# A four-stage network on one core: the first attention's weighing matmuls, operand stacking and loop form are rewritten, and the last stage transposes h in 32 bits

## What was changed

In the first attention a value tile of 32 columns per head now also has columns of ones, so that one matmul gives values and sums; the four groups' heads j are weighed together (4 steps per batch instead of 8), and two steps share one half of the accumulator. GpSimd picks the valid rows with constant columns and adds the halves. q and k parts are written to a DRAM scratch as one block and read back as stacked operands by five transfers, into three buffers; mask rows come from DRAM too. The sums travel through DRAM to a 128x32 layout for the reciprocal, and back through DRAM, repeated to 128x256. All 16 batches are unrolled, normalising and the rounding of the last stage's weights move to GpSimd, and the mixture's weights are staged after that rounding, because one of the rounded weights lies in their buffer. In the last stage the quantised h stays in 32 bits with the rounding constant still added; the copy after the transpose takes it off.

```diff
-            def weigh(b, tile, c):
...
-                for k in range(2):
-                    g, j = group_and_place(tile, k)
-                    nc.tensor.matmul(pv[32 * g:32 * g + 32, 0:D], vst[b.parity][:, c, GH * g + j, :],
-                                     probs[tile % 2][:, k, c, :], **flags)
-                for k in range(2):
-                    g, j = group_and_place(tile, k)
-                    row = 32 * ((g + 2) % GROUPS)
-                    last = nc.tensor.matmul(pv[row:row + 32, D:2 * D], sum_cols[:, j, :],
-                                            probs[tile % 2][:, k, c, :], **flags)
+            def weigh(b, j):
+
+                if j == 0:
+                    wait(pe, s["vst_ready"], 2 * b + 2)
+                    wait(pe, s["evac_done"], b)
+                wait(pe, s["exp_done"], 8 * b + 2 * j + 2)
+                half = j // 2
+                for c in range(2):
+                    for g in range(GROUPS):
+                        last = nc.tensor.matmul(pv[32 * g:32 * g + 32, half * D:(half + 1) * D], vst[b % 2][:, c, GH * g + j, :],
+                                                probs[(2 * j + g // 2) % 4][:, g % 2, c, :],
+                                                start=j % 2 == 0 and c == 0, stop=j % 2 == 1 and c == 1)
+                last.then_inc(s["pv_done"], 1)
...
+    PASS1 = 4, 5, 5, 2
...
+            for b in range(B):
+                n = b + 1
                 done = 0
+                for j in range(GH):
+                    count = PASS1[j] if n < B else 0
+                    pass2(b, 2 * j)
+                    pass2(b, 2 * j + 1)
+                    for k in range(count):
+                        pass1(n, done)
+                        done += 1
+                        if k == 1 and j == 0:
+                            project_v(n)
+                        if k == 1 and j == 2 and b + 3 < B:
+                            project_qk(b + 3)
...
+                    if j > 0:
+                        weigh(b, j - 1)
+                if n < B:
+                    transpose_max(n)
+                weigh(b, 3)
```

```diff
+            def store_qk(n):
+
+                wait(sp, s["hi_done"], 2 * n + 2)
+                wait(sp, s["lo_done"], 2 * n + 2)
+                sp.dma_start(qk_dram.ap()[n].rearrange("i p q t -> p i (q t)"),
+                             split[n % 2][:].rearrange("p i q t -> p i (q t)").bitcast(F32)).then_inc(s["store_in"], 16)
+
+            def load_qk(n):
+                buffer, landed = n % 3, s["kq_in"]
+                wait(sp, landed, 16 * KQ_DMAS * n)
+                wait(sp, s["p2_ready"], 8 * (n - 2))
...
+                wait(sp, s["store_in"], 16 * (n + 1))
+                sp.dma_start(qst[buffer][0:96, :, :].bitcast(F32),
+                             bass.AP(qk_dram, 2 * n * P * 3 * D, [[D, 96], [32 * 3 * D, GROUPS], [1, D]])).then_inc(landed, 16)
+                for j in range(GH):
+                    sp.dma_start(kst[buffer][24 * j:24 * j + 24, :, j, :].bitcast(F32),
+                                 bass.AP(qk_dram, (2 * n + 1) * P * 3 * D + 24 * j * D,
+                                         [[D, 24], [32 * 3 * D, GROUPS], [1, D]])).then_inc(landed, 16)
...
+            for b in range(B + 2):
+                if 0 < b and b + 2 < B:
+                    store_qk(b + 2)
+                if b >= 2:
+                    store_inverse(b - 2)
+                if 1 <= b <= B:
+                    store_pv(b - 1)
+                if b >= 2:
+                    repeat_inverse(b - 2)
+                if 0 < b and b + 2 < B:
+                    load_qk(b + 2)
+                if b >= 2:
+                    load_inverse(b - 2)
+                if 1 <= b <= B:
+                    move_sums(b - 1)
+                    load_sums(b - 1)
+
+            wait(sp, s["bit_chain"], 2 + 9)
             for j in range(M_STAGES):
                 sp.dma_start(shared["stage"][:, W_COLS * j:W_COLS * (j + 1)], shared["mix_dram"][j]).then_inc(shared["mix_staged"][j], 16)
```

```diff
             def inverse(b):
-                wait(dve, s["evac_done"], 3 * b.number + 3)
-                nc.vector.reciprocal(rinv[:], sums[:]).then_inc(s["rin_done"], 1)
+                wait(dve, s["sums_in"], 16 * (b + 1))
+                nc.vector.reciprocal(sums[b % 2][:], sums[b % 2][:]).then_inc(s["rc_done"], 1)
...
+            def choose(b):
+
+                wait(pool, s["evac_done"], b + 1)
+                wait(pool, s["fin_done"], 2 * b)
+                settle()
+                nc.gpsimd.tensor_scalar(part[:], pvs[b % 2][:, 1, :], cst[:, 18:19], 1.0,
+                                        ALU.mult, ALU.mult).then_inc(s["chosen"], 1)
...
+            def finish(b):
+                wait(pool, s["rinv_in"], 16 * (b + 1))
+                wait(pool, s["chosen"], 3 * b + 3)
+                settle()
+                nc.gpsimd.tensor_tensor(outs[:], outs[:], rinv[b % 2][:], ALU.mult).then_inc(s["fin_done"], 1)
...
-            def stack_k(b):
...
-                for j in range(2):
-                    nc.vector.tensor_scalar(kst[b.parity][:, :, j, :], krep[b.parity][:].bitcast(F32), cst[:, C_SEL + j:C_SEL + j + 1],
-                                            None, ALU.mult).then_inc(s["kst_dve"], 1)
```

```diff
-    hq = [sb(f"hq{i}", [P, FF], BF16) for i in range(2)]
+    hq = [sb(f"hq{i}", [P, FF]) for i in range(2)]
...
-    h_tr = ps("h_tr", FF, BF16)
+    h_tr = ps("h_tr", FF)
...
             def quantise(b):
                 wait(dve, s["h_chain"], 4 * b.number + 4)
-                wait(dve, s["hq_done"], b.number)
-                nc.vector.tensor_scalar(hs[:], h[b.parity][:], hr[:, b.parity:b.parity + 1], col(hqs, b),
-                                        ALU.mult, ALU.mult).then_inc(s["hs_done"], 1)
-                wait(dve, s["hs_done"], b.number + 1)
                 wait(dve, s["ht_ready"], b.number - 1)
-                nc.vector.tensor_scalar(hq[b.parity][:], hs[:], ROUND, ROUND, ALU.add, ALU.subtract).then_inc(s["hq_done"], 1)
+                nc.vector.tensor_scalar(hq[b.parity][:], h[b.parity][:], col(hqs, b), ROUND,
+                                        ALU.mult, ALU.add).then_inc(s["hq_done"], 1)
...
-                    last = nc.tensor.transpose(h_tr[:, c * P:(c + 1) * P], hq[b.parity][:, c * P:(c + 1) * P], ident[:])
+                    last = nc.tensor.transpose(h_tr[:, c * P:(c + 1) * P], hq[b.parity][:, c * P:(c + 1) * P], ident_f[:])
...
-                nc.scalar.activation(hq_t[b.parity][:], h_tr[:], ACT.Copy).then_inc(s["ht_read"], 1)
+                nc.scalar.activation(hq_t[b.parity][:], h_tr[:], ACT.Identity, bias=unmagic[:, 0:1]).then_inc(s["ht_read"], 1)
```

More of the change, by code:

```diff
@@ L132, in attention0 @@
     misc = ps("a_misc", 512)
[L134 to L147, removed]
+    names = """set_done weights_in stats_done rstd_done zero_done const_done mrow_in mstore_in consts_in gate_done
+        xn_ready qk_psum full_done hi_done lo_done v_psum vt_ready vst_ready p1_ready mx_done mt_ready shift_done
+        p2_ready exp_done pv_done evac_done rc_done chosen fin_done bit_in bit_sums bit_mean bit_chain
+        store_in kq_in pv_out sums_out sums_in inv_out rep_out rinv_in""".split()
+    s = {n: sem(n) for n in names}
+    load_in = [sem(f"load_in{i}") for i in range(4)]
+    LOADS = ((0, 1), (1, 4), (4, 8), (8, 16))
+    group_of = [i for i, (a, z) in enumerate(LOADS) for _ in range(a, z)]
+    KQ_DMAS = 7
+    PASS1 = 4, 5, 5, 2
     with nc.Block() as block:
@@ L168, in distribute_k @@
[L168 to L176, removed]
@@ new lines, in store_pv, with move_sums @@
+            def store_pv(b):
+                wait(sp, s["evac_done"], b + 1)
+                sp.dma_start(pv_dram.ap()[b].rearrange("p h t -> p (h t)"),
+                             pvs[b % 2][:].rearrange("p h t -> p (h t)")).then_inc(s["pv_out"], 16)
+            def move_sums(b):
+                wait(sp, s["pv_out"], 16 * (b + 1))
+                for half in range(2):
+                    sp.dma_start(bass.AP(sum_dram, b * HEADS0 * D + 2 * half * D, [[4 * D, GROUPS], [D, 2], [1, D]]),
+                                 bass.AP(pv_dram, b * P * 2 * D + 16 * (1 - half) * 2 * D + half * D,
+                                         [[32 * 2 * D, GROUPS], [8 * 2 * D, 2], [1, D]])).then_inc(s["sums_out"], 16)
@@ new lines, in load_inverse @@
+            def load_inverse(b):
+                wait(sp, s["rep_out"], 16 * (b + 1))
+                wait(sp, s["rinv_in"], 16 * b)
+                wait(sp, s["fin_done"], 2 * (b - 1))
+                sp.dma_start(rinv[b % 2][:], rep_dram.ap()[b]).then_inc(s["rinv_in"], 16)
+            load_x(0)
+            load_ctx(0)
+            load_mask(0)
+            sp.dma_start(mask_in, mask.rearrange("b o t -> (b o) t")).then_inc(s["mrow_in"], 16)
+            for dst, src in ((w_sb[:, 2, :], wv), (bv_row[:].unsqueeze(1), bv.partition_broadcast(P)),
+                             (mask_col[:], shared["mask_col_dram"]), (ident[:], shared["ident_dram"]),
```

(290 more changed lines are left out.)

468 lines of the change are left out of this document (202 added, 266 removed).

## The computation

```python
# block 1, for each of 16 batches: target = layernorm(x) , source = ctx, both 128 x 256
q = Wq @ target + bq;  k = Wk @ source + bk;  v = Wv @ source + bv      # 128 x 256
q, k, v = (a.reshape(16 heads, 8, 256) for a in (q, k, v))
dot = einsum('hdt,hds->hts', q, k) / sqrt(8)
dot = mask * dot - (1 - mask) * 1e6                # mask[t] * mask[s]
amap = softmax(dot, axis=-1) * mask
x = x + tanh(g_xattn[0]) * einsum('hts,hds->hdt', amap, v).reshape(128, 256)
...
# block 4: xq, hq are rounded to 8-bit steps after an rms norm, weights to -1, 0, 1
h = silu(xq @ w_gate.T) * (xq @ w_up.T)            # 128 x 1024 per batch
hn = h * rsqrt(mean(h * h) + 1e-6)
scale = 127 / max(abs(hn), 1e-5)
hq = round(hn * scale) / scale
x = x + tanh(g_ffn[1]) * (hq @ w_down.T)
```

## The kernel as it stood

| | us |
|---|---|
| median of three runs | 1336.9 (1336.8 to 1338.87) |
| the profiled execution | 1339.33 |
| its span | 1337.4 |
| TensorE busy in the span | 1178.4 (88%) |
| VectorE busy | 942.9 (71%) |
| ScalarE busy | 588.4 (44%) |
| GpSimd busy | 325.1 (24%) |

### One profiled run, no edit

The page is one execution under the profiler, slowest core; times in us unless marked ns, Lnnn a source line. Parts: engine busy times, 40 slices in busy tenths (PEclk is TensorE's granted clock), DMA queues, the critical chain, the costliest instruction groups (busy, mean ns, idle before and its releaser), DMA issues. The chain is left out here.

```text
span 1337.4 us, 23237 instructions
## 1 busy us (share of the span) xinstructions
PE 1178.4 (88%) x7422; PEld 829.5 (62%) x7422; DVE 942.9 (71%) x1786; ACT 588.4 (44%) x905; POOL 325.1 (24%) x469
## 2 busy tenths in 40 slices
PE   3799999999985899999999857999999999995676
PEld 1344444444443677777778646888888888884343
DVE  5788888887875665555554456778777877876896
ACT  3354545454543452233322244444545444553664
POOL 4123232323201000000000023334334434431751
PEclk9999999999986899999999978999999999999887
DMA  7111111111201211000000030000000000000000
GB/s 252 43 36 49 38 48 37 48 36 48 80 1 34 83 48 48 1 1 0 0 0 0 4 119 4 10 4 5 8 4 4 4 8 4 0 1 1 9 24 32
DMA packets 33478, 39.26 MB, mean 29 GB/s; under 512 B 8560, under 2 KB 29424, under 8 KB 32880
## 3 DMA queue, kind: packets, MB, share of 16 engines
q1 hardware_dynamic: 33424, 38.57, 9.4%
HBM read 24.64 MB, written 2.10 MB: 20 GB/s over the span
## 5 line engine op out<-in xcount | busy, mean ns | idle before, releaser
L553 ACT ACTIVATE a_probs<-a_p 128x1024 f32<-128x1024 f32 x128 | 130.9, 1023 | 179.9 <-PE a_p L263 179.9
L419 DVE TENSOR_REDUCE a_mx<-a_p 128x2 f32<-128x512 f32 x256 | 170.2, 684 | 44.2 <-PE a_p L244 43.7
L1673 POOL TENSOR_SCALAR c_ms<-c_ssq 128x4 f32<-128x4 f32 x80 | 16.4, 205 | 588.0 <-DVE c_ssq L1424 588.0
L279 PE MATMUL a_pv<-a_probs,a_vst 128*32 128x256 f32 x1024 | 155.0, 394 | 0.8 <-issue 0.7
L284 PE MATMUL a_pv<-a_probs,a_sum_cols 128*32 128x256 f32 x1024 | 155.0, 394 | 0.0
L244 PE MATMUL a_p<-a_kst,a_qst 128*128 128x512 f32 x256 | 124.2, 501 | 21.4 <-DVE a_mx L419 9.9
L981 DVE TENSOR_TENSOR m_sg<-m_sg,m_u 128x512 f32<-128x512 f32 x68 | 46.7, 687 | 127.4 <-PE m_u L790 119.2
L1082 ACT ACTIVATE m_sg<-m_g 128x512 f32<-128x512 f32 x68 | 40.7, 599 | 194.8 <-PE m_g L790 194.8
L263 PEld LDWEIGHTS a_p<-a_qst,a_kst 128*128 128x128 f32 x512 | 73.9, 193 | 50.3 <-issue 40.1
L244 PEld LDWEIGHTS a_p<-a_kst,a_qst 128*128 128x128 f32 x256 | 49.1, 197 | 87.8 <-issue 62.1
L263 PE MATMUL a_p<-a_qst,a_kst 128*128 128x256 f32 x512 | 92.3, 303 | 12.4 <-ACT a_qst L546 12.4
(11 more groups left out here) (247 smaller groups left out, 2981.5 us busy)
## 6 DMA issues: line engine op xcount, KB each, us to landing
stage<-in_mix_w_dram SPq DMA_DIRECT2D x17, 384.0 KB, 3.1
a_krep<-a_split SPq DMA_DIRECT2D x180, 32.0 KB, 1.9
a_qrep<-a_split SPq DMA_DIRECT2D x180, 32.0 KB, 1.8
stage<-in_att_w_dram SPq DMA_DIRECT2D x10, 512.0 KB, 4.6
a_bit_f<-in_bit_w_dram SPq DMA_DIRECT2D x1, 3072.0 KB, 10.7
x<-in_x_dram SPq DMA_DIRECT2D x4, 512.0 KB, 8.9
a_maskb<-in_mask_dram SPq DMA_DIRECT2D x1, 2048.0 KB, 7.7
a_ctx<-in_ctx_dram SPq DMA_DIRECT2D x16, 128.0 KB, 2.1
```

What stands on the lines that cost most here:

```text
L279: nc.tensor.matmul(pv[32 * g:32 * g + 32, 0:D], vst[b.parity][:, c, GH * g + j, :], probs[tile % 2][:, k, c, :], **flags)
L419: nc.vector.tensor_reduce(mx[:, tc, head:head + 2], p1[pair][:].rearrange("p (h s) -> p h s", h=2), AX.X, ALU.max).then_inc(s["mx_done"], 1)
L553: nc.scalar.activation(probs[tile % 2][:].rearrange("p k c t -> p (k c t)"), p2[tile % 2][:], ACT.Exp).then_inc(s["exp_done"], 1)
```

## On the chip

New time over old: 1.0087, so slower.

The changed kernel takes 1349.83 us (median of four runs, 1346.53 to 1350.64), the kernel before 1337.23 us beside it. The ratio is 1.0087, with a 95% interval of 1.0068 to 1.0106: slower by 0.9%.

A forecast was written before the change was run, and what follows sets the result against it. The prediction took TensorE, busy 43.3 of every 46 us, to bound the first attention's steady stretch. From 1337 us it took 40, added 10 for transfers and later weights, and took 8 for the last stage: 1299 us, range 1262 to 1335.

The forecast's parts named there:

- The step that failed: End of the first attention: the weight rounding leaves VectorE's last steps, an unsized deduction from some 12 us of serial transfers.
- The saving in the steady part: First attention: half the weighing rounds take about 4.7 us per batch off TensorE; net 2.5 us, 40 us over 16.
- the one given back: First attention: maxima's scores in longer runs, paced by VectorE's 683 ns reduction, not the 478 ns matmul, cost 2 us per batch.
- The end of the first attention: Last batch: six serial transfers before its residual, some 12 us, less rounding leaving VectorE; with mixture weights loaded later, +10 us.
- The last stage: Last stage, VectorE busy 55 of 60 us: a dropped pass saves 846 ns per batch; counted 0.5 us per batch, 8 us.
- The prediction's way to a slower kernel: First attention: single transfer queue cannot keep 20 us per batch; 24 us and a longer tail give 1350 us; slower 0.14.

## Review

### Why the prediction was wrong

The prediction was 1299 us with a range of 1262 to 1335, and a faster kernel; the kernel took 1349.83 us, against 1337.23 us before.

**The main cause** is nine rounding operations of 7.1 us for the last stage's weights, which the change placed on GpSimd behind its wait for the sums' inverses from DRAM and ahead of the work that the transfer queue waits for. They lengthened nine batches from about 17.5 us to 23 to 26 us. With the rounding moved ahead of that wait, and nothing else changed, the kernel took 1283.06 us, 67 us less and faster than the kernel before.

**The step that failed** is the one about the rounding: the prediction counted it only as work that leaves VectorE's last steps, a small gain, and never asked what it costs where it goes, nor who waits for GpSimd there. On VectorE the kernel before did one such operation on 128x2048 in 1.23 to 1.28 us; on GpSimd it takes 7.1 us, 64 us for the nine. That alone would not have mattered: in one such batch GpSimd stood idle for 10.75 us. It mattered because of its place in a ring of waits: the low parts of q and k from GpSimd, their store and the loads by the queue, the inverse back to GpSimd. The steps of this ring add up to 24.8 us, 7.1 of them the rounding, and that was the period. The Trainium skill, in "GPSIMD Engine Reference", section 3.1, lists an addition of two inputs of N = 2048 32-bit numbers as 1.96 times slower on GpSimd than on VectorE. For the one-input operation of this case the traces show 5.6 to 5.8 times, and the measurement decides.

**A second term was missing altogether**: the start. The prediction's sum had no term for it. In the changed kernel the first exponential came 24.6 us later than before, because ScalarE summed the last stage's weights, which landed at 66 us, ahead of the copy of the first row maxima. With the sums moved into the second batch alone, the kernel took 1325.97 us, 24 us less, and by 0.8% faster than the kernel before. So mending either misplacement was enough for a gain; with the rounding and the sums both moved, the kernel took 1259.88 us.

**The saving in the steady part had the right mechanism and was put at half its size.** Predicted were 4.7 us per batch less weighing on TensorE and 2 us given back in the first pass of the scores, 2.5 us net (the two make 2.7) or 40 us in all. With the rounding and the sums both moved, the weighing of one batch took 4.3 us of TensorE's time where it took 9.3, and a batch 17.3 to 18 us where it took 22.4: 4.4 to 5.1 us net. The term that was mis-sized is the one given back: TensorE waited for VectorE's reductions 13.4 us in 175 us of ten batches, 1.3 us per batch, where it had waited 0.5 before, so 0.8 us and not 2. From the first exponential to the last weighing matmul that kernel was 82 us shorter than the kernel before; of this the nine long batches left the changed kernel 18.3 us.

**The end of the first attention** was put at +10 us: six transfers in a row, some 12 us, less the rounding that leaves VectorE there, and the mixture's weights loaded later. Measured: 13.8 us more between the last weighing matmul and the mixture, and no loss in the mixture itself. The term was a little small; that it is the chain of transfers was read from the trace and not tried by itself.

**The last stage** was put at -8 us and became 12.0 us shorter, by the two traces: one pass of VectorE less per batch, and a transpose on 32 bits that takes 273 ns in place of 244 to 255. VectorE's busy time in this block fell by 11.7 us, from 87.5 to 75.8, about the whole of it. The mechanism agrees; but the mean granted clock of the block also rose, from 0.81 to 0.94, and no run tried this part by itself.

**The prediction's way to a slower kernel** was that the single transfer queue, with six landings to wait for and some 17 transfers to issue per batch, could not keep a period of 20 us: 24 us per batch and 1350 us in all. The numbers came out, 24.8 us in the nine batches and 1349.83 us, but by luck: the reason given was only half of it. With the rounding moved and the queue's work unchanged (15 transfers per batch by its list), the same queue kept a period of 17.3 to 18.4 us, and the total of 1350 us also holds the late start, which that sentence did not name. The queue was slow because, issuing in order, it stood still 119 us for one engine. The Trainium skill says in "DMA: Bandwidth & Descriptors", section "Anatomy of one DMA — SWDGE (gpsimd) path", that a semaphore wait happens on the issuing sequencer before dispatch; that section describes another issuing path, but the trace agrees for this queue: between 217.8 and 229.4 us of one such batch it issued nothing, and every later transfer stood behind that wait.

**The clock** went down with this and is not its cause. In 163 to 386 us of the changed kernel TensorE was busy 165 of 223 us and the mean granted clock was 0.83, between its levels of 1.2 and 2.4 GHz; in 73 to 163 us, busy 80 of 90, it was 1.00. The ring's 24.8 us contain no step of TensorE, so a slower TensorE does not lengthen them. With the rounding moved alone TensorE was busy 150 of 167 us from 163 us on, and the clock was 1.00.

### What to carry to other kernels

Work that moves to an idle engine has to be priced on that engine and placed in its order: ask what the engine does next, and which queue or engine waits for that. When two in-order engines, or an engine and a transfer queue, wait for each other once per batch, add up the loop's steps; that sum is a floor for the period. Filler work is best placed ahead of the longest wait in it: behind that wait it cost 67 us here, and ahead of it the batches with filler took as long as those without, 17.3 to 18.4 us. And a rewritten start needs its own term in the sum: look at what stands ahead of the first step on each engine, and when its data lands.

### What the hardware showed that was not expected

A one-input operation on 128x2048 32-bit numbers with two scalar steps took 7.09 to 7.17 us on GpSimd, and 1.23 to 1.28 us (the median of three, for each of the three steps) on VectorE in the kernel before, 5.6 to 5.8 times. On a smaller tile the gap was narrower: normalising 128x256 took 1.22 us on GpSimd and 0.40 us on VectorE, 3.1 times.
